# A routing scatter on GpSimd with one small fill per token tile in place of four

## What was changed

Of the four fills of `aa_row` in each token tile one is left, behind the second scatter. The two scatters of a tile then follow each other directly. The wait on `paced` that stands ahead of a fill asks for the fill before it, as it did.

```diff
                     pool.indirect_dma_start(
                         out=slot_rows, out_offset=bass.IndirectOffsetOnAxis(ap=slot[:, w, T:T + 1], axis=0),
                         in_=stage[:, T, :], in_offset=None).then_inc(scattered[T % GT // (GT - LAG)], 16)
-                    for k in range(2):
-                        if T or w or k:
-                            pool.wait_ge(paced, 4 * T + 2 * w + k)
-                        pool.memset(aa_row[:, :], 0.0).then_inc(paced, 1)
+                if T:
+                    pool.wait_ge(paced, T)
+                pool.memset(aa_row[:, :], 0.0).then_inc(paced, 1)
```

## The computation

```python
def _L0_ffn_ref(x, gate_w, ...):
    xf = x.reshape(-1, 256)                       # 4096 tokens
    weights, idx = _gate(xf, gate_w, gate_b)      # 2 of 16 experts for each token
    combine = (one_hot(idx, 16) * weights[..., None]).sum(1)
    h1 = einsum('td,edi->tei', xf, We1) + be1
    h3 = einsum('td,edi->tei', xf, We3) + be3
    yo = einsum('tei,eid->ted', silu(h1) * h3, We2) + be2
    y = einsum('te,ted->td', combine, yo)
    z = (silu(xf @ ws1 + bs1) * (xf @ ws3 + bs3)) @ ws2 + bs2
    return (y + z).reshape(shape)

x = x + _L0_xattn_ref(ctx_1024, _layernorm(x))
x = x + _L0_ffn_ref(_layernorm(x), ...)
```

## The kernel as it stood

| | |
|---|---|
| time, median of 3 runs | 479.98 us (478.16 to 482.1) |
| the profiled execution | 482.54 us, span 480.5 us |
| busy: PE, DVE, ACT, POOL | 69%, 74%, 45%, 37% of the span |
| the chain that ended last: POOL | 16% of the span: `slot_rows` L594 11%, `aa_row` L600 4% |
| L594, the scatters to `slot_rows` | 64 of 990 ns, 63.4 us in all |
| L600, the fills of `aa_row` | 128 of 173 ns, 22.2 us in all |

### Its profile

One profiled execution on the slowest core, in us unless ns is written; L12 is line 12 of the kernel. 1 busy time (PEld: TensorE's weight loads), 2 busy tenths in 40 slices (PEclk: granted clock), 3 DMA queues, 4 the chain that ended last, 5 costly groups with the idle time before them and its releaser, 6 DMA issues.

```text
span 480.5 us, 10965 instructions
## 1 busy us (share of the span) xinstructions
PE 329.8 (69%) x2360; PEld 257.2 (54%) x2361; DVE 357.6 (74%) x2007; ACT 217.5 (45%) x588; POOL 177.0 (37%) x310
## 2 busy tenths in 40 slices
PE   5860100008992287898999991069999999999972
PEld 4750100008992154455554550059999999998541
DVE  4958999999999917985988631017777777776687
ACT  3656100002216508677773110036666666664691
POOL 8100100000000000277777777705666666666100
PEclk9995555556555568897999997559999999999998
DMA  8503898990001010022223662244556554554994
GB/s 323 209 5 83 252 293 221 200 330 13 27 1 54 17 34 1 13 78 77 78 78 111 211 250 77 77 122 136 162 171 168 159 165 135 166 160 179 411 346 160
DMA packets 48362, 69.11 MB, mean 144 GB/s; under 512 B 10486, under 2 KB 38588, under 8 KB 46655
## 3 DMA queue, kind: packets, MB, share of 16 engines
q1 hardware_dynamic: 41423, 51.76, 35.4%
q0 software_dynamic: 6864, 16.86, 9.9%
q10 hardware_dynamic: 32, 0.02, 0.0%
HBM read 39.33 MB, written 31.24 MB: 147 GB/s over the span
## 4 chain that ended last, share of the span: by engine, by line
DVE 34%; PE 32%; POOL 16%; issue 8%; ACT 5%; DMA 3%; POOLq 0%; SPq 0%; DVEq 0%; ACTq 0%
PE psT L1113 14%; POOL slot_rows L594 11%; PE psT L1123 7%; POOL aa_row L600 4%; DVE V L1312 4%; DVE R L1280 4%; PE psD L1103 4%; DVE A L1318 3%; DVE M L1286 3%; DVE F L1278 2%; DVE mask L1308 2%; DVE M L1276 2%; DVE A L1319 2%; ACT back L816 2%; PE psT L1011 1%
## 5 line engine op out<-in xcount | busy, mean ns | idle before, releaser
L1113 PE MATMUL psT<-xsT,w_now 128*128 128x128 f32 x632 | 85.2, 279 | 0.0
L594 POOL DMA_INDIRECT slot_rows<-stage,slot x64 | 63.4, 990 | 42.5 <-issue 22.1
L1113 PEld LDWEIGHTS psT<-xsT,w_now 128*128 128x128 f32 x632 | 78.6, 195 | 0.1
L1011 PE MATMUL psT<-x2T,sw 128*128 128x512 f32 x128 | 57.8, 594 | 0.5 <-DVE silu L1347 0.5
L917 PE MATMUL psT<-ident,xk 128*128 128x128 f32 x64 | 14.5, 406 | 59.3 <-DMA xk<-in_x 59.3
L607 POOL DMA_INDIRECT results<-ys_near,idx x40 | 39.4, 984 | 34.7 <-issue 21.3
L1103 PE MATMUL psD<-ident,xs 128*128 128x128 f32 x158 | 31.2, 280 | 26.9 <-DMA xs<-slot_rows 26.9
L1123 PE MATMUL psT<-w,hgT 128*128 x158 | 47.2, 382 | 0.6 <-DVE ys_far L1531 0.6
L584 POOL IOTA tile_no<- 128x79 f32 x1 | 0.2, 216 | 125.2 <-PE psT L956 125.2
L607 POOL DMA_INDIRECT results<-ys_far,idx x39 | 38.4, 984 | 21.6 <-issue 16.0
L690 ACT ACTIVATE xT<-psT 128x512 f32<-128x512 f32 x16 | 8.7, 594 | 80.2 <-PE psT L917 80.2
(11 more groups left out here) (244 smaller groups left out, 802.0 us busy)
## 6 DMA issues: line engine op xcount, KB each, us to landing
xs<-slot_rows SPq DMA_DIRECT2D x79, 129.0 KB, 2.2
back<-results SPq DMA_DIRECT2D x8, 1024.0 KB, 11.7
slot_rows<-fill SPq DMA_DIRECT2D x32, 129.0 KB, 3.7
xc<-in_x SPq DMA_DIRECT2D x4, 1024.0 KB, 8.9
xk<-in_x SPq DMA_DIRECT2D x4, 1024.0 KB, 12.0
out<-xk SPq DMA_DIRECT2D x7, 512.0 KB, 5.8
w<-in_L_ffn_We SPq DMA_DIRECT2D x1, 2048.0 KB, 13.1
b<-in_L_ffn_be SPq DMA_DIRECT2D x1, 2048.0 KB, 10.7
```

What stands on the lines that cost most here:

```text
L594: pool.indirect_dma_start(out=slot_rows, out_offset=bass.IndirectOffsetOnAxis(ap=slot[:, w, T:T + 1], axis=0), in_=stage[:, T, :], in_offs ...
L1011: mm = pe.matmul(psT[m][w][:, :, :].rearrange("p a b -> p (a b)"), (sw1, sw3)[w][:, c, m * P:(m + 1) * P], x2T[:, g, c, :], start=(c == 0) ...
L1113: mm = pe.matmul(psH[c % 2][:, lo:lo + P], w_now[:, c % 4, k, lo:lo + I], xsT[:, c % 2, k, :], start=(k == 0), stop=(k == KC - 1))
```

## Timing with the edit

Change in run time: -5.6%.

| | before | after |
|---|---|---|
| time, median of 10 runs each | 480.26 us (478.16 to 482.31) | 453.53 us (451.85 to 455.55) |
| the profiled execution | 482.54 us, span 480.5 us | 452.70 us, span 450.9 us |

The ratio is 0.944 with a 95% interval of 0.942 to 0.946: the kernel became faster by 26.7 us. Two executions of one kernel can lie 4 us apart, so the two spans, 29.6 us apart, differ a little more than the medians do.

The account below looks back on a forecast made before the run. GpSimd's instruction stream was taken to set the end of the scatter stage. From 480.26 us, 19.2 us saved over 32 tiles and 1 to 2 us at the low clock gave 459 us, range 453 to 469 us.

Parts of the forecast that it names:

- The larger saving that the prediction named, 24 us: GpSimd's scatter stage: the saving over 32 tiles if the 0.16 us gap between a tile's two scatters went away.
- GpSimd sets the end of the stage, and what it saves reaches the end of the kernel.: Scatter stage: the other engines finish first, so nearly all GpSimd saves reaches the end, up to about 24 us.
- A tile takes 2.86 us and 32 tiles save 19.2 us.: GpSimd's scatter stage: three fills of 0.20 us go per tile, gaps stay, so 3.46 us becomes 2.86; 19.2 us saved.
- At most about 24 us can reach the end, and the rows are loaded behind VectorE's end at 292.4 us.: Start of expert loop: first rows loaded at about 295 us instead of 314.6, after VectorE ends; gain up to about 24 us.
- A pause of TensorE of some 7 us instead of 26.8 saves 1 to 2 us at the low clock.: Expert loop: a shorter TensorE pause before it means less low-clock running, an estimated 1 to 2 us saved.
- Scatters without fills between them stall.: DMA queue, strongest way to slower: every second scatter at 2.26 us gives about 502 us; slower by over 1%: 0.07.

## Afterwards

### Why the prediction of 459 us missed the size of the gain

The main cause of the outcome is the linked pair in GpSimd's own instruction stream. Before, every scatter was followed by two fills of the same block, the second waiting for the first. With all four fills of a tile kept and that wait taken away, by a second block for the second fill, the kernel took 460.63 us in place of 480.24, 19.6 of the 26.7 us that the change brought. With one linked pair put back into the changed kernel it took 471.58 us in place of 453.53; with the same two fills set apart, one behind each scatter, 454.09 us.

The measured 453.53 us lies 0.5 us above the lower end of the range of 453 to 469 us, and that is luck. The larger saving that the prediction named, 24 us, was to come from the gap between the two scatters of a tile going away; that gap grew instead, and another one shrank.

- **GpSimd sets the end of the stage, and what it saves reaches the end of the kernel.** This held. The last fill behind the scatters ended 27.8 us earlier (312.74 to 284.93), the expert loop began 27.4 us earlier, and the time fell by 26.7 us.
- **A tile takes 2.86 us and 32 tiles save 19.2 us.** This step failed. The prediction took away three fills of 0.20 us and kept the gap of 0.57 us at the start of a tile, without a reason for it. The scatter there still has its two waits, for its rows (`staged`) and for its destinations (`routed`), and the gap is 0.16 us. The gap between the two scatters, kept at 0.16 us, became 0.30. A tile takes 0.97 + 0.30 + 0.96 + 0.18 + 0.16 = 2.57 us, and the stage became 27.6 us shorter.
- **Where the 0.57 us came from.** The gap appears only where two things meet. Behind a linked pair, a scatter with no wait of its own started after 0.16 us, and one with the two waits after 0.57 us. The same scatter with the two waits started after 0.16 or 0.17 us behind one fill and behind two unlinked fills. That the pair brings the gap is shown; why it does is not. The theory was a queue that takes waits and scatters in advance, and that cannot do so while the second fill's wait is open. But before the change the wait for `staged` is recorded at 238.5 us, ahead of the pair's end at 238.70, and the scatter starts at 239.27; after the change the wait is at 208.6 and the scatter at 208.68 us. So the queue had taken that wait while the pair ran, and what fills the 0.57 us stays open.
- **The wait cost a second time.** Two linked fills take 0.40 us; two unlinked ones start 0.10 us apart and take 0.29 us together. "GPSIMD Engine Reference" of the Trainium skill (Instruction dispatch) says that the completion of an instruction gates what waits on its semaphore, and that the next one may start on a core while others still write; the two overlapping fills agree. Both costs together, 0.41 us of gap and twice 0.11 us of overlap, make 0.63 of the 0.64 us by which a tile with four unlinked fills (2.82 us) is shorter than one with four linked ones (3.46 us).
- **At most about 24 us can reach the end, and the rows are loaded behind VectorE's end at 292.4 us.** This failed too. The loop began 27.4 us earlier and the rows were loaded at 287.1 us. VectorE's last work before its pause were copies of expert weights for the loop, which did not hold the load back. What came near to a limit is TensorE, whose part of the shared expert ends at 288.4 us, 0.98 us before its first expert matmul.
- **A pause of TensorE of some 7 us instead of 26.8 saves 1 to 2 us at the low clock.** The number came close, with 2.2 us, but the step failed: no row stood behind it, and a pause of that length saves nothing here. With four unlinked fills TensorE paused 8.44 us, its clock in the first 7.2 us of the loop was 0.58 against 0.61 before, and from its first expert matmul to the end took 163.9 us against 163.7. In the changed kernel the pause was only 0.98 us; the clock stayed at 1.00, and that gave the 2.2 us.
- **Scatters without fills between them stall.** This did not happen. With no fill at all the scatters took 993 ns on average against 990 before. The one long scatter of 2.26 us had its like in the changed kernel, 2.19 us, and without any fill, 2.22 us.

### What to carry to other kernels

On GpSimd a short instruction that waits for the one just ahead of it can cost more than its own duration: here the two fills lost their overlap of 0.11 us, and a scatter with waits behind them came 0.41 us later. When such a pair is removed, do not carry the gap behind it over into the new sum; look for a place in the trace where the same instruction stands behind something that is not linked. Where the order of two writes does not matter, two blocks, or a wait for an older instruction, can take the cost away without removing the work, as in the kernels of 460.63 and 454.09 us. An estimate of what a shorter pause saves at the low clock needs a row with a pause of that length.

### What the runs showed of the hardware that was not expected

- A fill of 128x77 that stands alone between two scatters costs next to nothing: scatters 0.30 us apart with nothing between them became 0.34 us apart (0.18 + 0.16) with a fill.
- Two fills without a link start 0.10 us apart, although one is 0.19 us long in the profile.
- Two linked fills behind the second scatter of each of 32 tiles made the kernel 17.5 us slower than the same two fills set one behind each scatter (471.58 against 454.09 us), though a fill is only 0.2 us long. Of this 2.8 us lie in the expert loop (164.2 against 161.4 us), behind a pause of TensorE of 20.57 us in place of 0.35.
- Once TensorE had paused 8.44 us, the loop behind it was as long as behind 26.75 us (163.9 and 163.7 us); behind 0.98 us it was 161.5 us.
